# One buffer made 128 bytes longer and two small ones moved to the end of SBUF, in a compressed interaction network

## The chip, the cores and the metric

The kernel runs on one core of one Trainium2 chip. The metric is the device time of the whole launch in microseconds (us); the kernel before takes 2071.14 us, the median of 3 runs (2070.71 to 2071.33).

## The reference

The input x has 2048 rows b, 32 fields m and an embedding d of 32. Three layers follow each other; each multiplies every channel of h with every field of x, elementwise in d, and contracts the products with a weight.

```python
h = x
for i, (W, b) in enumerate(zip(Ws, bs)):
    O, H = W.shape[0], h.shape[1]
    z = jnp.einsum('bhd,bmd,ohm->bod', h, x, W.reshape(O, H, F))
    z = jax.nn.relu(z + b[None, :, None])
    if i < n_layers - 1:
        half = O // 2
        h, direct = (z[:, :half, :], z[:, half:, :])
    else:
        direct = z
    directs.append(direct)
return jnp.sum(jnp.concatenate(directs, axis=1), axis=-1)
```

Layers 0 and 1 have 128 outputs (64 go on as h, 64 are summed over d), layer 2 has one. The output is 2048 x 129, in float32.

## The kernel before, in words

The rows are cut into 128 chunks of 16 rows; a chunk has 16 x 32 = 512 columns. A slab is 4 chunks. The input is first copied in DRAM into `x_chunks`, from where it is loaded in several arrangements: `x4` (L214), `xlo` (L218), `xhi` (L222), `xa` and `xb` (L233), `xq` (L237).

Layer 0 of a chunk: VectorE (DVE) writes four tiles of products, `prod0` (L620), TensorE (PE) contracts them as float32 with `w0T` (L404) and adds a tile `prod16r` with two float32r weights, `w16h` and `w16l` (L406, L407). ScalarE (ACT) writes the result with bias and relu to `direct` (L490).

Layer 1, the main work: the 64 channels of h are needed in two arrangements, held in the PSUM banks `ha` and `hb`. `ha` is copied by ACT from `direct` (L497). `hb` has the channels spread in another order over the partitions. SyncE (SP) issues three DMAs from `direct` to the SBUF buffer `hbs` (the spread copy of h, L227), and ACT copies `hbs` to `hb` (L504). There are 16 tiles of products for each chunk. Twelve are written by DVE to `prod1` (L626), four through the PSUM bank `dp` (L635). Each tile is split into a high part in float32r, `prodh`, written by ACT (L478 from `prod1`, two tiles at a time; L484 from `dp`), and a low part, `prodl`, which is the difference, written by GpSimd (POOL, L341, two tiles at a time) or, for `dp`, by DVE (L640). PE then does three matmuls for each tile (L416): `prodh` and `prodl` with `w1Th`, and `prodh` with `w1Tl`, 48 for a chunk.

Layer 2, once a slab: PE contracts `h2` (L425), DVE multiplies with `xq` into `v` (L646), PE sums (L430), ACT applies relu (L523), DVE sums over d into `z2s` (L652), which is stored to DRAM (L241). After the last chunk the stored rows are read back into `z2c` (L309, L311), PE transposes `sums` (L462), DVE and ACT gather the output in `outT`, a view of `prod1` (L706, L586), and one DMA writes it (L314).

Each engine has its own instruction stream, written out by hand in the order in which it runs, with semaphores between them. Every engine works a chunk or two ahead of the one that needs its result.

The buffers in SBUF are allocated one behind the other, in the order of their `sb(...)` lines, each rounded up to a multiple of 32 bytes in each partition. The first 16,384 bytes of a partition are reserved, and four constants of 32 bytes follow, so that `x4` starts at byte 16,512. The lines that matter are L62 to L83 and L95 to L103.

Of the kernel before, what the change touches and what calls it, by code (L numbers as in the profile page):

```python
# [11 lines left out]
P = 128  # L12
# [4 lines left out]
def cin_kernel(nc, r_x, W0, b0, W1, b1, W2, b2, out):  # L17
# [11 lines left out]
    C = 512  # L29
    CB = C // D  # L30
# [13 lines left out]
    NPROD = 12  # L44
# [7 lines left out]
    with ExitStack() as ctx:  # L52
        def sb(name, shape, dtype=F32):
            return ctx.enter_context(nc.sbuf_tensor(name, shape, dtype))
# [14 lines left out]
        prod16 = sb("prod16", [P, C])  # L69
        prod16r = sb("prod16r", [P, C], F32R)  # L70
        WDBL = 3 * F * (2 * F + 1)
        prod1flat = sb("prod1", [P, max(NPROD * C, WDBL)])
        prod1 = prod1flat[:, 0:NPROD * C].rearrange("p (t n) -> p t n", n=C)
        prodh = sb("prodh", [P, 2 * NT, C], F32R)
        prodl = sb("prodl", [P, 2 * NT, C], F32R)
# [2 lines left out]
        h2 = sb("h2", [P, 2, C])  # L78
        v = sb("v", [P, C])
        z2 = v[0:BUFS, :]  # L80
        z2s = sb("z2s", [P, CB])
        z2c = sb("z2c", [P, CB])
        sums = sb("sums", [P, B])  # L83

        w0raw = h2[:, :, :].rearrange("p a n -> p (a n)")
# [15 lines left out]
        small = sb("biases_and_qsel", [P, 7])  # L101
        b0s, b1s, b2s = (small[:, n:n + 1] for n in range(3))
        ident = sb("ident", [P, P])  # L103
        qsel = small[:, 3:7]

        z0 = ps("z0", [P, C])
# [624 lines left out]
```

## Time and profile before

| | |
|---|---|
| median of 3 runs | 2071.14 us |
| the profiled execution, its own time | 2071.62 us |
| its span, from the first to the last instruction | 2069.7 us |
| PE busy | 2021.9 us (98%) |
| DVE busy | 1929.7 us (93%) |
| POOL busy | 1899.2 us (92%) |
| ACT busy | 1653.1 us (80%) |
| DMA queue of SP, share of the 16 engines | 80.7% |
| mean granted clock of PE, share of full speed | 0.994 |

Matmuls overlap each other in the records, so the mean duration of one is longer than the time from its start to the next one's start. The chain of waits gives the latter. An engine's idle time matters only where the chain of waits passes through it.

### The profile page before, as it was taken

Reading aid. Unit: us, or ns where it says so; the run is one execution under the profiler, and the core shown is the slowest. Engines: PE = TensorE matmul, PEld = TensorE weight load, DVE = VectorE, ACT = ScalarE, POOL = GpSimd, SP = SyncE. Lnnn points to the kernel's source line nnn. Section 1 sums busy time; section 2 is a strip of 40 time slices with the busy share of each in tenths; the row PEclk is TensorE's granted clock in tenths of the full one; section 3 lists DMA queues with packets and bytes.
Section 4 is the critical chain, followed back from the end, with each engine's and each line's share of the span. In section 5 each row is a group of like instructions: output and inputs, shape, how many; then the busy total and the mean of one; then the engine's idle time right before and its main releaser. Section 6 shows DMA issues by size and latency. Waiting matters only on the chain.

```text
span 2069.7 us, 31929 instructions
## 1 busy us (share of the span) xinstructions
PE 2021.9 (98%) x7656; PEld 1411.7 (68%) x7656; DVE 1929.7 (93%) x1879; ACT 1653.1 (80%) x2250; POOL 1899.2 (92%) x844
## 2 busy tenths in 40 slices
PE   3899999999999999999999999999999999999998
PEld 1676777677777667766767766777776777776675
DVE  4999999999999999999999999999999999999996
ACT  2888888888888888888888888888888888888885
POOL 0999999999999999999999999999999999999996
PEclk9899999999999999999999999999999999999999
DMA  8889878888888888887888788788788888888861
GB/s 202 181 184 201 184 178 195 194 181 196 184 185 187 194 188 188 183 192 185 189 199 185 177 196 189 183 199 184 179 195 193 184 194 183 187 186 193 186 156 34
DMA packets 286063, 380.48 MB, mean 184 GB/s; under 512 B 107552, under 2 KB 107552, under 8 KB 285792
## 3 DMA queue, kind: packets, MB, share of 16 engines
q1 hardware_dynamic: 285136, 378.72, 80.7%
q10 hardware_dynamic: 912, 1.59, 0.2%
q8 instruction: 6, 0.10, 0.0%
q14 instruction: 9, 0.07, 0.0%
HBM read 345.53 MB, written 17.84 MB: 176 GB/s over the span
## 4 chain that ended last, share of the span: by engine, by line
PE 96%; SPq 1%; POOL 1%; DMA 1%; ACT 0%; issue 0%; DVE 0%; POOLq 0%; DVEq 0%; ACTq 0%
PE z L416 69%; PE z L404 21%; PE uz L425 2%; PE uz L430 1%; PE z L407 1%; PE z L406 1%; POOL prodl L341 1%; DMA x_chunks<-in_r_x_dram 1%; SPq L214 0%; SPq L207 0%; SPq L218 0%; DMA hbs<-direct 0%; ACT prodh L478 0%; SPq L233 0%; POOLq L52 0%
## 5 line engine op out<-in xcount | busy, mean ns | idle before, releaser
L341 POOL TENSOR_TENSOR prodl<-prod,prodh 128x1024 fp32r<-128x1024 f32 x768 | 1818.3, 2406 | 126.4 <-ACT prodh L478 124.0
L478 ACT CAST prodh<-prod 128x1024 fp32r<-128x1024 f32 x768 | 800.8, 1047 | 179.8 <-PE z L416 85.9
L416 PE MATMUL z<-prodh,w1Th 128*128 128x512 f32 x2048 | 816.4, 399 | 15.4 <-POOL prodl L341 15.4
L416 PE MATMUL z<-prodh,w1Tl 128*128 128x512 f32 x2048 | 810.0, 396 | 0.0
L416 PE MATMUL z<-prodl,w1Th 128*128 128x512 f32 x2048 | 808.8, 395 | 0.0
L416 PEld LDWEIGHTS z<-prodh,w1Th 128*128 128x128 f32 x2048 | 385.7, 188 | 157.2 <-issue 54.0
L404 PE MATMUL z<-prod,w0T 128*128 128x512 f32 x1024 | 465.0, 597 | 7.4 <-DVE prod L620 6.0
L416 PEld LDWEIGHTS z<-prodh,w1Tl 128*128 128x128 f32 x2048 | 385.4, 188 | 92.1
L416 PEld LDWEIGHTS z<-prodl,w1Th 128*128 128x128 f32 x2048 | 386.0, 188 | 89.5
L640 DVE TENSOR_TENSOR prodl<-dp,prodh 128x512 fp32r<-128x512 f32 x512 | 349.7, 683 | 75.0 <-ACT prodh L484 74.9
L484 ACT CAST prodh<-dp 128x512 fp32r<-128x512 f32 x512 | 299.5, 585 | 132.2 <-DVE dp L635 101.1
L404 PEld LDWEIGHTS z<-prod,w0T 128*128 128x128 f32 x1024 | 195.5, 191 | 206.5 <-issue 193.3
L620 DVE TENSOR_TENSOR prod<-xps,xlo 128x2048 f32<-128x2048 f32 x128 | 292.2, 2283 | 12.2 <-ACT xps L471 10.8
L626 DVE TENSOR_TENSOR prod<-hb,xhi 128x2048 f32<-128x2048 f32 x128 | 291.9, 2280 | 0.0
L626 DVE TENSOR_TENSOR prod<-ha,xhi 128x2048 f32<-128x2048 f32 x128 | 291.8, 2280 | 0.0
L635 DVE TENSOR_TENSOR dp<-hb,xlo 128x512 f32<-128x512 f32 x256 | 179.1, 700 | 8.8
L635 DVE TENSOR_TENSOR dp<-ha,xlo 128x512 f32<-128x512 f32 x256 | 177.8, 695 | 4.9 <-ACT ha L497 0.5
L626 DVE TENSOR_TENSOR prod<-hb,xlo 128x1024 f32<-128x1024 f32 x128 | 155.4, 1214 | 0.0
L626 DVE TENSOR_TENSOR prod<-ha,xlo 128x1024 f32<-128x1024 f32 x128 | 155.2, 1213 | 0.0
L497 ACT COPY ha<-direct 64x512 f32<-64x512 f32 x256 | 149.6, 584 | 4.7
L490 ACT ACTIVATE direct<-z,biases_and_qsel 128x512 f32<-128x512 f32 x128 | 88.2, 689 | 32.6 <-PE z L407 28.5
L406 PE MATMUL z<-prod16r,w16h 128*128 128x512 f32 x128 | 101.5, 793 | 0.5 <-POOL prod16r L336 0.5
(58 smaller groups left out, 795.7 us busy)
## 6 DMA issues: line engine op xcount, KB each, us to landing
xlo<-x_chunks SPq DMA_DIRECT2D x512, 256.0 KB, 6.3
xhi<-x_chunks SPq DMA_DIRECT2D x512, 256.0 KB, 4.2
x<-x_chunks SPq DMA_DIRECT2D x512, 64.0 KB, 1.9
hbs<-direct SPq DMA_DIRECT2D x256, 64.0 KB, 2.0
hbs<-direct SPq DMA_DIRECT2D x128, 128.0 KB, 2.3
x_chunks<-in_r_x_dram SPq DMA_DIRECT2D x132, 64.0 KB, 2.4
xa<-x_chunks SPq DMA_DIRECT2D x64, 128.0 KB, 4.9
xb<-x_chunks SPq DMA_DIRECT2D x64, 128.0 KB, 4.4
```

Source lines behind the costliest of these rows:

```text
L341: nc.gpsimd.tensor_tensor(prodl[:, part(n, j), :], prod1[:, part(n, j), :], prodh[:, part(n, j), :].bitcast(F32), ALU.subtract).then_inc(s ...
L404: nc.tensor.matmul(z0[:, :], w0T[:, t, :], prod0[:, t, :], start=(t == 0), stop=False)
L406: nc.tensor.matmul(z0[:, :], w16h[:, k, :], prod16r[:, :], start=False, stop=False)
L416: mm = nc.tensor.matmul(z, w, p, start=first and t == FIRST[n] and m == 0, stop=last and t == FIRST[n] + COUNT[n] - 1 and m == len(passes) ...
L478: nc.scalar.copy(prodh[:, part(n, j), :], prod1[:, part(n, j), :]).then_inc(s_hi[n], 1)
L484: nc.scalar.copy(prodh[:, FIRST[n], :], dp[:, :]).then_inc(s_dh, 1)
L490: nc.scalar.activation(direct[:, k, :], z0[:, :], RELU, bias=b0s[:, :]).then_inc(s_r0, 1)
L497: last = nc.scalar.copy(h1[0][H * half:H * half + H, :], direct[H:O, k, :])
L620: nc.vector.tensor_tensor(prod0[:, :, :], xps[:, :].unsqueeze(1).broadcast_to([P, T0, C]), xlo[:, k, :, :], ALU.mult).then_inc(s_p0, 1)
L626: nc.vector.tensor_tensor(prod1[:, tiles(n), :], h1[SIDE[n]][:, :].unsqueeze(1).broadcast_to([P, COUNT[n], C]), x_of(n, k), ALU.mult).then ...
L635: nc.vector.tensor_tensor(dp[:, :], h1[SIDE[n]][:, :], xlo[:, k, TILE0[n], :], ALU.mult).then_inc(s_dp, 1)
L640: nc.vector.tensor_tensor(prodl[:, FIRST[n], :], dp[:, :], prodh[:, FIRST[n], :].bitcast(F32), ALU.subtract).then_inc(s_lo[n], 1)
```

## The change

`prod1` grows from 6,240 to 6,272 elements for each partition, from 24,960 to 25,088 bytes, which is 49 x 512. `z2s` and `z2c`, 64 bytes each, are allocated behind `ident` rather than behind `v`. No instruction, wait or DMA is added, removed or moved in any stream.

```diff
-        prod1flat = sb("prod1", [P, max(NPROD * C, WDBL)])
+        prod1flat = sb("prod1", [P, -(-WDBL // P) * P])
...
         z2 = v[0:BUFS, :]
-        z2s = sb("z2s", [P, CB])
-        z2c = sb("z2c", [P, CB])
         sums = sb("sums", [P, B])
...
         ident = sb("ident", [P, P])
+        z2s = sb("z2s", [P, CB])
+        z2c = sb("z2c", [P, CB])
```

The byte addresses in a partition, those of before from the built program, those of after by adding up:

| buffers | before | mod 512 | after | mod 512 |
|---|---|---|---|---|
| `x4`, `xlo`, `xhi`, `xq`, `prod0`, `xa`, `xb`, `prod16`, `prod16r` | 16512 to 84096 | 128 | the same | 128 |
| `prod1` | 86144 | 128 | 86144 | 128 |
| `prodh` | 111104 | 0 | 111232 | 128 |
| `prodl` | 143872 | 0 | 144000 | 128 |
| `direct` | 176640 | 0 | 176768 | 128 |
| `hbs` | 184832 | 0 | 184960 | 128 |
| `h2` | 186880 | 0 | 187008 | 128 |
| `v` | 190976 | 0 | 191104 | 128 |
| `z2s` | 193024 | 0 | 224672 | 416 |
| `z2c` | 193088 | 64 | 224736 | 480 |
| `sums`, `w0T`, `w16h`, `w16l`, `w1Th`, `w1Tl`, `w2s` | 193152 to 223872 | 128 | the same | 128 |
| `biases_and_qsel`, `ident` | 224128, 224160 | 384, 416 | the same | 384, 416 |

## Rows read from the trace of the kernel before

**Rows 1.** The page: the chain that ended last, share of the span by engine.
```profile
PE 96%; SPq 1%; POOL 1%; DMA 1%; ACT 0%; issue 0%; DVE 0%; POOLq 0%; DVEq 0%; ACTq 0%
```
**Rows 2.** Busy time by stretch: engines' busy us (x instructions), PEclk, DMA share, GB/s.
```profile
500.00:1000.00 500.00, 500.00 (x1900) 349.38 (x1900) 477.19 (x465) 410.49 (x560) 474.05 (x208) 1.00 0.83 188
...
2030.00:2070.00 40.00, 29.57 (x130) 21.79 (x128) 20.55 (x26) 18.29 (x25) 23.45 (x10) 0.96 0.11 39
```
**Rows 3.** The chain of waits, 1003 to 1042 us: start us, us, what.
```profile
1007.49 0.24 PE z L407
...
1024.90 0.23 PE z L407
1025.14 11.20 PE z L416 x48
```
**Rows 4.** Timeline of the last chunk: start us, us, engine, line, operation.
```profile
2054.01 0.40 PE L416 MATMUL z<-prodh,w1Th 128*128 128x512 f32 x1
...
2057.28 0.40 PE L416 MATMUL z<-prodh,w1Tl 128*128 128x512 f32 x1
```
**Rows 5.** Groups by line and form: busy us, mean ns of one, idle before, releaser.
```profile
L416 PE MATMUL z<-prodl,w1Th 128*128 128x512 f32 x2048 | 808.8, 395 | 0.0
...
L407 PE MATMUL z<-prod16r,w16l 128*128 128x512 f32 x128 | 50.6, 395 | 0.0
```
**Rows 6.** The same view, ACT and DVE groups.
```profile
L640 DVE TENSOR_TENSOR prodl<-dp,prodh 128x512 fp32r<-128x512 f32 x512 | 349.7, 683 | 75.0 <-ACT prodh L484 74.9
L484 ACT CAST prodh<-dp 128x512 fp32r<-128x512 f32 x512 | 299.5, 585 | 132.2 <-DVE dp L635 101.1 <-PE z L416 27.9
...
L471 ACT COPY xps<-x 128x512 f32<-128x512 f32 x128 | 76.2, 596 | 5.0 <-DMA x<-x_chunks 5.0
L504 ACT COPY hb<-hbs 128x512 f32<-128x512 f32 x128 | 75.7, 591 | 16.8 <-DMA hbs<-direct 13.7
...
L696 DVE TENSOR_TENSOR w1Tl<-z,w1Th 128x512 fp32r<-128x512 f32 x4 | 2.7, 686 | 1.5 <-ACT w1Th L574 1.5
L574 ACT CAST w1Th<-z 128x512 fp32r<-128x512 f32 x4 | 2.3, 585 | 6.2 <-PE z L393 6.2
```
**Rows 7.** The same view, POOL groups.
```profile
L341 POOL TENSOR_TENSOR prodl<-prod,prodh 128x1024 fp32r<-128x1024 f32 x768 | 1818.3, 2406 | 126.4 <-ACT prodh L478 124.0
...
L336 POOL TENSOR_TENSOR prod16r<-prod,prod16r 64x512 fp32r<-64x512 f32 x32 | 41.4, 1292 | 3.3 <-ACT prod16r L510 0.9
L331 POOL TENSOR_TENSOR prod<-xa,xb 128x512 f32<-128x512 f32 x32 | 41.0, 1280 | 24.9 <-DMA xb<-x_chunks 24.9
...
L321 POOL MEMSET biases_and_qsel<- 128x4 f32 x1 | 0.1, 101 | 0.0
```
**Rows 8.** DMA issues: operation, count, KB each, median us from issue to landing.
```profile
x<-x_chunks SPq DMA_DIRECT2D x512, 64.0 KB, 1.9
hbs<-direct SPq DMA_DIRECT2D x256, 64.0 KB, 2.0
hbs<-direct SPq DMA_DIRECT2D x128, 128.0 KB, 2.3
```
**Rows 9.** Timeline, 1020 to 1040 us: SP's issue of the spread copy and its reader.
```profile
1026.09 1.83 SPq L227 DMA_DIRECT2D hbs<-direct  x3
...
1033.26 0.59 ACT L504 COPY hb<-hbs 128x512 f32<-128x512 f32 x1
```
**Rows 10.** The chain of waits, pieces of the start and the end.
```profile
43.52 6.68 DMA hbs<-direct
...
52.42 4.69 POOL prodl L341 x2
...
2035.88 14.23 POOL prodl L341 x6
```
**Rows 11.** Timeline after the last chunk.
```profile
2064.63 0.22 ACT L586 COPY prod<-z2c 128x16 f32<-128x16 f32 x1 [2.42 <-DMA z2c<-z2s]
2064.64 0.67 DVE L706 COPY prod<-hb 128x512 f32<-128x512 f32 x1
```

## The prediction

> **What bounds the kernel now.** I read the chain that ended last first: PE holds 96% of the span [rows 1]. The busy time by stretch says the same: in a 500 us stretch PE is busy for 500.00 us, DVE for 477.19 and POOL for 474.05, ACT for 410.49, and the DMA engines for 0.83 of it, with a granted clock of 1.00, the 2.4 GHz level [rows 2]. So between the start and the last chunk the time is the number of matmuls times the distance from one start to the next, and nothing else. The chain of waits gives that distance: 48 matmuls of layer 1 in 11.20 us, 233.3 ns each [rows 3]. The other engines have slack of 500 - 477.19 = 22.8 us (DVE) and 500 - 474.05 = 26.0 us (POOL) in each 500 us. Outside this steady part other work is on the path only at the start and at the end [rows 10, 11].
>
> **What the change really moves.** It has no instruction, no wait and no DMA in it. It changes addresses. By the allocator's order everything up to `prod1` stays, and so does everything from `sums` on, since the 128 bytes that `prod1` gains are those that `z2s` and `z2c` give up. What moves, all by the same 128 bytes, is `prodh`, `prodl`, `direct`, `hbs`, `h2` and `v`. The size of `prod1` becomes a multiple of 512, its address does not: it starts 128 bytes past one, because four constants of 32 bytes lie ahead of `x4`. Before, the 384 odd bytes of `prod1` happened to cancel that, and the six buffers lay at a multiple of 512. After, they lie 128 bytes past one, as all the others do. So the question is whether any reader or writer is slower or faster at 128 than at 0, or with all its operands at the same place in a 512-byte line. The trace of before holds both cases for nearly every operation.
>
> **PE reading `prodh` and `prodl`.** Before, the moving operand lies at 0 and the weights at 128. L407 is the same float32r matmul of 128x512 with its moving operand `prod16r` at 128 and weights at 128, just what L416 will be. Its mean is 395 ns, L416's 395 ns [rows 5], and its pieces of the chain are 0.24 and 0.23 us, against 233.3 ns [rows 3]. I take a change of nothing. The bound is the rounding of the means: each is good to half a ns, so their difference to 1 ns either way, and 2048 x 3 = 6144 matmuls make 6.1 us, up or down. That reading addresses near or far from other traffic matters is spoken against by the end of the kernel: from 2054.01 to 2057.28 us are 14 starts, 233.6 ns each [rows 4], in a stretch in which the DMA share is down to 0.11 [rows 2]. L404 reads buffers that don't move. L425 and L430 read `h2` and `v`, which do, but are 192 instructions; 1 ns each is 0.2 us.
>
> **ACT and DVE.** The cast from PSUM into `prodh` (written at 0) takes 585 ns, the one into `w1Th` (written at 128) 585 ns. DVE's subtraction from PSUM and `prodh` into `prodl` (all at 0) takes 683 ns, the one with `w1Th` and `w1Tl` (at 128) 686 ns. ACT's copy from SBUF to PSUM takes 591 ns from `hbs` (at 0) and 596 ns from `x4` (at 128) [rows 6]. If these 3 and 5 ns were due to the address, DVE would lose 512 x 3 ns = 1.5 us in all and ACT 128 x 5 = 0.6 us. Both are small against DVE's slack of 22.8 us in each 500, so PE's busy time covers them. I take nothing.
>
> **POOL, the one engine whose operands change against each other.** L341 reads `prod1` (128) and `prodh` (0) and writes `prodl` (0); after, all three are at 128. L331 and L336 have all operands at 128 and take 1280 and 1292 ns for 512 elements in each partition, L341 2406 for 1024 [rows 7]. To compare them a fixed part has to be taken off. With 101 ns, the small memset [rows 7], L331 runs at (1280 - 101) / 512 = 2.303 ns an element and L341 at (2406 - 101) / 1024 = 2.251; if that gap is the address, L341 rises to 101 + 1024 x 2.303 = 2459 ns, by 53, and by L336 to 101 + 2 x 1191 = 2483, by 77. With a fixed part of 154 ns (2 x 1280 - 2406) there is no gap, and with 300 ns L341 would fall to 300 + 2 x 980 = 2260, by 146. I take nothing, because 154 is nearest to the only fixed duration in the rows. In the steady part even +77 ns is covered: 208 POOL instructions in 500 us x 77 ns = 16 us of 26.0 us of slack [rows 2]. Where no cover stands is the end: six L341 are 14.23 us of the chain [rows 10], and a few at the start; some eight in all, so +0.6 us at the upper end and -1.2 us at the lower.
>
> **The spread copy of h.** Its source `direct` and its destination `hbs` both move from 0 to 128. A DMA of 64 KB into `x4`, at 128, lands in 1.9 us, one into `hbs`, at 0, in 2.0 us [rows 8], so a destination at 128 costs nothing to be seen; that of a source in SBUF at 128 is not in the trace. I bound it by the worst row, the 2.3 us of the 128 KB copy against 2.0, +0.3 us a copy, and by -0.1 us below. In the steady part it is covered: the three copies are issued by 1026.09 + 1.83 = 1027.92 us and read at 1033.26 [rows 9], 5.3 us later, while landing takes 2.3. Only the first copy is on the path (6.68 us, behind other loads) [rows 10]: +0.3 us at most, and I take nothing. The Trainium skill speaks against the change here ("DMA: Bandwidth & Descriptors", section "How a descriptor splits into AXI transactions"): a piece that doesn't start on a multiple of 256 bytes fetches from the boundary below and pays for the bytes that it doesn't use. By its count a 2,048-byte row would take 8 + 7 x 8 + 4 = 68 beats rather than 64, 6% more, an estimate from that page; on the 6.68 us it would make the sum 0.4 us longer and nothing more, as the rest is covered.
>
> **`z2s` and `z2c`.** `z2s` is stored once a slab, off the path, and `z2c` is read at 2064.63 us by L586, done at 2064.85, while DVE's last copy runs from 2064.64 to 2065.31 and the output waits for both [rows 11]. A landing later by up to 0.46 us costs nothing. I take nothing.
>
> **Sum.** 2071.62 us, the profiled execution's own time (its span of 2069.7 and 1.9 around it), + 0 for PE, ACT, DVE and POOL, + 0 to 0.3 for the first spread copy, gives 2071.6; that execution is 0.5 us above the median of the runs, so 2071.2 for a median. Its own bounds: PE -6.1 and +6.1, POOL -1.2 and +0.6, DMA -0.1 and +0.3. The PE bound comes from rounding alone, and two equal means make the middle of it much likelier than its ends; I halve it and get 2067 to 2075.5.
>
> **Rivals.**
> *POOL becomes the bound* (the other side: slower). Three operands at the same offset in a 512-byte line could make its reads collide more than L331 and L336 show. It decides from 26.0 us / 208 = 125 ns an instruction on. At +200 ns, 208 x 200 = 41.6 us, less 26.0, is 15.6 us in each 500, and 62 us over the four such stretches that the steady part has: 2133 us. For it: L341 is the only group whose operands shift against each other. Against it: L331 and L336 already have all operands at 128, and bound it at 77 ns.
> *The spread copy comes late* (slower). It decides when landing takes over 5.3 us rather than 2.3; at 6.3 us each chunk would lose up to 1.0 us, 128 us in all: 2199 us. Against it: 2.0 us beside 1.9 for a neighbour at 128 [rows 8].
> *The matmuls' distance changes* (faster or slower). 1 ns on each L416 is 6.1 us: 2065 or 2077. If it shrank much, DVE would bind at 477.19 of 500 [rows 2], so four stretches give back 91 us at most and 1980 us is the floor. For it: moving operand and weights are now at the same offset. Against it: L407 has this already and shows the same distance.
> *The change doesn't do what it says.* If it was meant to put the buffers on multiples of 512, it does the reverse, and any gain meant by it is already in the kernel before. That leads to the forecast's time or to the slower rivals, and is why I give slower a little more than faster.
>
> **Chances.** A difference of 0.2% (4.1 us) is about what a measurement of this kernel can tell from none. Forecast, within that: 0.85. POOL the bound 0.03, the spread copy late 0.02, matmuls farther apart 0.04: slower 0.09. Matmuls closer by 1 ns or more: faster 0.06. The range holds the forecast alone, which leaves out less than 2 in 10.
>
> **What would show it.** In the profile after: 48 matmuls of L416 again in 11.15 to 11.20 us in the chain; PE busy 500.00 in 500 us; L341 within 2260 to 2483 ns, most likely 2406; L484 585, L640 683 to 686 and L504 591 to 596 ns; the spread copy landing in 2.0 to 2.3 us; the wait of ACT for it only once, at the start. The forecast is wrong if L416's distance leaves 233.3 ns, if PE waits for POOL in the middle of the run, or if L504 waits for its DMA more than once.

## The result, and the profile after

The changed kernel takes 2037.44 us, the median of 4 runs (2036.12 to 2039.73), against 2071.23 us (2070.71 to 2071.79, 4 runs) of the kernel before on the same chip: a ratio of 0.9838, 95% interval 0.9821 to 0.9855. It is 34 us, 1.6%, faster. The forecast of 2071.2 us, and its range of 2067 to 2075.5, missed. The profiled execution took 2036.63 us with a span of 2034.5.

The page of the changed kernel, its chain by engine and the groups that answer to [rows 1, 5 to 8]:

```profile
PE 1985.2 (98%) x7656; PEld 1408.8 (69%) x7656; DVE 1928.7 (95%) x1879; ACT 1644.3 (81%) x2250; POOL 1898.3 (93%) x844
...
PE 94%; POOL 2%; SPq 1%; DMA 1%; ACT 1%; issue 0%; DVE 0%; POOLq 0%; DVEq 0%; ACTq 0%
...
L341 POOL TENSOR_TENSOR prodl<-prod,prodh 128x1024 fp32r<-128x1024 f32 x768 | 1817.5, 2410 | 92.7 <-ACT prodh L478 90.3
...
L416 PE MATMUL z<-prodl,w1Th 128*128 128x512 f32 x2048 | 797.5, 389 | 0.0
...
L484 ACT CAST prodh<-dp 128x512 fp32r<-128x512 f32 x512 | 300.1, 586 | 141.2 <-DVE dp L635 111.6
L640 DVE TENSOR_TENSOR prodl<-dp,prodh 128x512 fp32r<-128x512 f32 x512 | 349.7, 683 | 53.7 <-ACT prodh L484 49.2
...
hbs<-direct SPq DMA_DIRECT2D x256, 64.0 KB, 2.0
hbs<-direct SPq DMA_DIRECT2D x128, 128.0 KB, 2.3
```

DVE's and POOL's busy time is what it was, to 1 us: 1929.7 and 1928.7, 1899.2 and 1898.3. PE's fell from 2021.9 to 1985.2. Its group L416 with `prodl` has a mean of 389 ns, before 395 [rows 5], and its two other groups of L416 fell from 399 to 394 ns and from 396 to 390. No group of another engine shown here moved by more than 4 ns. By stretch and by group:

```profile
500.00:1000.00 500.00, 500.00 (x1936) 354.61 (x1934) 485.49 (x473) 415.03 (x569) 480.32 (x212) 1.00 0.86 192
...
L407 PE MATMUL z<-prod16r,w16l 128*128 128x512 f32 x128 | 50.6, 395 | 0.0
...
L504 ACT COPY hb<-hbs 128x512 f32<-128x512 f32 x128 | 75.6, 591 | 17.6 <-DMA hbs<-direct 14.5
```

PE is still busy for all of the 500 us, at the same granted clock of 1.00, but gets 1936 matmuls done in them rather than 1900 [rows 2]. The chain of waits of the changed kernel shows which, to be read beside [rows 3]:

```profile
1018.80 3.43 PE z L404 x8
1022.24 0.23 PE z L406
1022.47 0.23 PE z L407
1022.70 10.88 PE z L416 x48
```

The 48 matmuls of layer 1 take 10.88 us, 226.7 ns each from start to start, instead of 11.20 and 233.3. The eight of layer 0 take the same 3.43 us as before. Adding up the start-to-start distances over all records of L416 gives 1449.4 us before and 1414.7 after: 34.7 us less, of a span that is 35.2 us shorter. So all but half a us of the gain is 6144 matmuls that follow each other faster, and the question is why their own instructions, unchanged, do so.

### The profile page after: what moved, and what is told of

It reads as the page before. It is cut to its first block, busy times and chain, and to the rows that moved or that the text cites. A ratio compares the mean times of both kernels' runs of the same rounds, so it can differ in the third digit from the quotient of the medians.

```text
span 2034.5 us, 31929 instructions
## 1 busy us (share of the span) xinstructions
PE 1985.2 (98%) x7656; PEld 1408.8 (69%) x7656; DVE 1928.7 (95%) x1879; ACT 1644.3 (81%) x2250; POOL 1898.3 (93%) x844
## 4 chain that ended last, share of the span: by engine, by line
PE 94%; POOL 2%; SPq 1%; DMA 1%; ACT 1%; issue 0%; DVE 0%; POOLq 0%; DVEq 0%; ACTq 0%
PE z L416 67%; PE z L404 21%; POOL prodl L341 2%; PE uz L425 2%; PE uz L430 2%; PE z L407 1%; PE z L406 1%; DMA x_chunks<-in_r_x_dram 0%; SPq L214 0%; SPq L207 0%; DMA hbs<-direct 0%; SPq L218 0%; ACT prodh L478 0%; SPq L233 0%; POOLq L52 0%
## 5 line engine op out<-in xcount | busy, mean ns | idle before, releaser
L416 PE MATMUL z<-prodh,w1Th 128*128 128x512 f32 x2048 | 806.2, 394 | 17.3 <-POOL prodl L341 17.3
L416 PE MATMUL z<-prodh,w1Tl 128*128 128x512 f32 x2048 | 798.2, 390 | 0.0
L416 PE MATMUL z<-prodl,w1Th 128*128 128x512 f32 x2048 | 797.5, 389 | 0.0
L416 PEld LDWEIGHTS z<-prodh,w1Th 128*128 128x128 f32 x2048 | 384.8, 188 | 148.9 <-issue 55.0
L404 PE MATMUL z<-prod,w0T 128*128 128x512 f32 x1024 | 464.2, 596 | 7.1 <-DVE prod L620 5.6
L416 PEld LDWEIGHTS z<-prodh,w1Tl 128*128 128x128 f32 x2048 | 384.9, 188 | 81.9
L416 PEld LDWEIGHTS z<-prodl,w1Th 128*128 128x128 f32 x2048 | 385.1, 188 | 78.9
L484 ACT CAST prodh<-dp 128x512 fp32r<-128x512 f32 x512 | 300.1, 586 | 141.2 <-DVE dp L635 111.6
L640 DVE TENSOR_TENSOR prodl<-dp,prodh 128x512 fp32r<-128x512 f32 x512 | 349.7, 683 | 53.7 <-ACT prodh L484 49.2
L404 PEld LDWEIGHTS z<-prod,w0T 128*128 128x128 f32 x1024 | 195.0, 191 | 204.2 <-issue 192.6
L406 PE MATMUL z<-prod16r,w16h 128*128 128x512 f32 x128 | 101.2, 791 | 1.1 <-POOL prod16r L336 1.1
```

The lines of the kernel that those rows point to most:

```text
L404: nc.tensor.matmul(z0[:, :], w0T[:, t, :], prod0[:, t, :], start=(t == 0), stop=False)
L406: nc.tensor.matmul(z0[:, :], w16h[:, k, :], prod16r[:, :], start=False, stop=False)
L416: mm = nc.tensor.matmul(z, w, p, start=first and t == FIRST[n] and m == 0, stop=last and t == FIRST[n] + COUNT[n] - 1 and m == len(passes) ...
L484: nc.scalar.copy(prodh[:, FIRST[n], :], dp[:, :]).then_inc(s_dh, 1)
L640: nc.vector.tensor_tensor(prodl[:, FIRST[n], :], dp[:, :], prodh[:, FIRST[n], :].bitcast(F32), ALU.subtract).then_inc(s_lo[n], 1)
```

## The experiments

Except where it says so, each kernel ran once, with a profile. The kernel before, run beside them, took 2072.66, 2069.49 and 2068.48 us in the first three groups and 2071.36 (median of 7, 2069.11 to 2072.83) in the fourth, so a difference of 4 us between two single runs says nothing. Line numbers shift by a few with each added pad: a line with `x48`, and every line with `prodh` or `prodl`, is L416 of the kernel before, and the lines of eight with `w0T` are its L404, whatever number they carry. "At 0" and "at 128" are bytes past a multiple of 512, "stream" is the operand that moves through PE (`prodh`, `prodl`).

**Which of the moved buffers.** e1 moves `prodh` and `prodl` alone, e2 everything else that the change moved.

```diff
+        sb("pad_prodh", [P, 32])
         prodh = sb("prodh", [P, 2 * NT, C], F32R)
         prodl = sb("prodl", [P, 2 * NT, C], F32R)
+        sb("pad_direct", [P, 96])
```

> Kernel before, with prodh and prodl alone moved from 0 to 128 past a multiple of 512 (pads of 128 bytes ahead of prodh and 384 ahead of direct); direct, hbs, h2 and v stay at 0, the weights at 128. Theory M (the place of the matmuls' moving operand decides, by itself or against the weights): about 2037 us, 48 matmuls of L416 in 10.88 us. Theory R (the rest that moved, direct, hbs, h2 and v, decides, through traffic beside PE): about 2071 us, 11.20 us. If both have a part: between.

e2 keeps `prodh` where it is and has a pad of 128 bytes ahead of `direct`; `z2s` and `z2c` stand at the end.

> The complement: prodh and prodl stay at 0; direct, hbs, h2 and v at 128, z2s and z2c at the end. Theory M: about 2071 us, 48 matmuls of L416 in 11.15 to 11.20 us. Theory R: about 2037 us, 10.88 us.

Measured: e1 2037.75 us, e2 2070.98 us. The chain of e1:

```profile
1008.59 10.88 PE z L418 x48
```

and of e2:

```profile
1024.45 11.20 PE z L417 x48
```

Theory M holds: the stream's buffers carry the whole effect. `direct`, `hbs`, `h2`, `v` and the two small buffers carry none, and so neither does the spread copy.

**By itself, or against the weights.** e3 has a pad of 384 bytes ahead of `w1Th` in the kernel before (streams 0, weights 0), e4 the same pad in the changed kernel (streams 128, weights 0).

```diff
+        sb("pad_w1Th", [P, 96])
         w1Th = sb("w1Th", [P, 2 * NT, O], F32R)
```

> Kernel before, with w1Th and w1Tl (and w2s) moved from 128 to 0 (pad of 384 bytes ahead of w1Th); prodh and prodl at 0 as before. Theory D (the offset of the moving operand against the weights decides; equal is fast): about 2037 us, 10.88 us for 48 matmuls. Theory A (the moving operand's own place decides, 128 fast and 0 slow): about 2071 us, 11.20 us.

> Changed kernel, with w1Th and w1Tl (and w2s) moved from 128 to 0; prodh and prodl at 128. Theory D (equal offsets are fast): slow again, about 2071 us, 11.20 us for 48 matmuls. Theory A (the moving operand's own place): about 2037 us, 10.88 us.

Measured: e3 2042.34 us, e4 2070.49 us. The chain of e3:

```profile
1011.23 10.91 PE z L417 x48
```

and of e4:

```profile
1025.26 11.16 PE z L418 x48
```

Theory D holds and A falls. With the kernel before (0, 128: slow) and the changed one (128, 128: fast) this is a full table: equal is fast at either place, unequal slow at either. The place of a buffer alone says nothing. The 5 us by which e3 missed its 2037 are taken up below, with layer 0.

**How far apart, and in which direction.** Five more distances, each by a pad ahead of `w1Th` in the changed kernel. All other buffers of layer 1 stay.

> Changed kernel with w1Th and w1Tl 256 bytes on (384 past a multiple of 512), prodh and prodl at 128. Theory D, period 512 (only equal offsets in a 512-byte line are fast): about 2071 us, 48 matmuls of L416 in some 11.2 us. Theory D, period 256: about 2037 us, 10.88 us.

> Changed kernel with w1Th and w1Tl 64 bytes on (192 past a multiple of 512), prodh and prodl at 128. Theory D with any step: about 2071 us, 11.2 us. Rival (pieces of 128 bytes, so that 64 bytes leave the operands in one): about 2037 us, 10.88 us. Between the two if the price grows with the distance.

> Changed kernel with w1Th and w1Tl 32 bytes on, the smallest step of the allocator. If any difference that is no multiple of 256 costs: about 2071 us, 11.2 us for 48 matmuls. If 32 bytes stay in one piece: 2037 us, 10.88 us. Between: the price grows with the distance (64 gave 2073, so then it is at its height from 64 on).

> Changed kernel with w1Th and w1Tl 192 bytes on, that is 64 below a multiple of 256. By a rule of multiples of 256: about 2071 us, 11.2 us for 48 matmuls. If only weights ahead of the stream (by 64 or 128) cost: 2037 us.

> Changed kernel with w1Th and w1Tl 224 bytes on, 32 below a multiple of 256. +32 gave 2073 us, +64 2073, +192 2052. If the price depends on the distance to the next multiple of 256 alone: 2071 us. If it is milder from above, as +192 hints: 2037 to 2052 us.

Measured, with e4 as 384 and the kernel before as 128. The distance is the mean over the records of two L416 in a row, without those over 260 ns:

| weights, bytes on from the stream, mod 512 | us | start to start, ns |
|---|---|---|
| 0 (changed kernel) | 2037.4 | 227.1 |
| 32 | 2072.7 | 233.4 |
| 64 | 2073.4 | 233.4 |
| 128 (kernel before) | 2071.2 | 232.8 |
| 192 | 2051.5 | 229.2 |
| 224 | 2073.9 | 233.2 |
| 256 | 2034.9 | 227.2 |
| 384 | 2070.5 | 232.4 |

Every distance tried that is no multiple of 256 costs, most of them the full 34 us, already at the allocator's smallest step. 256 costs nothing in its one run, so the period is 256 bytes and not the 512 of the change. The 192 is the odd one, about half the price, and nothing here explains it; the guess that it is milder from above fell with 224. Two of these chains, of the kernel with 256:

```profile
1006.28 10.88 PE z L418 x48
```

and of the kernel with 224:

```profile
1026.83 11.20 PE z L418 x48
```

**Which weights: the matmul's own, or those loaded beside it for the next?** f3 puts `w1Tl` alone at 0 (pad of 384 bytes ahead of it, changed kernel), f4 `prodl` alone (pad of 384 ahead of it in e1's layout, instead of the one ahead of `direct`).

> Changed kernel with w1Tl alone at 0; w1Th, prodh, prodl at 128. Theory L (what collides is the load of the next weights with the streaming operand of the matmul that runs; one load in three is then at another offset): a third of the 34 us back, about 2048 us, and 48 matmuls in 10.99 us. Rival S (a matmul's own stream against its own weights): also one in three, about 2048 us, so the time doesn't part them; the trace does: under L the longer start-to-start is that of the matmul during which w1Tl is loaded, the one with prodl, under S that of the one that uses w1Tl. Rival X (the state is all or nothing): 2037 or 2071 us.

> prodl alone at 0, prodh and both weights at 128 (direct, hbs, h2 and v at 0 as in the kernel before). Theory L and rival S: one stream in three is at another offset than the weights, about 2048 us, 48 matmuls in 10.99 us, and the longer start-to-start is that of the matmul with prodl. Rival X (all or nothing): 2037 or 2071 us.

Measured: 2063.16 and 2061.5 us. One operand in three costs not a third of the 34 us, as L and S both had it, but about three quarters, and X, all or nothing, falls too. In f3 the mean from the start of a matmul to the next start is 227.6 ns after `prodh,w1Th`, 232.4 after `prodl,w1Th` and 234.0 after `prodh,w1Tl`: two of three are long, where L and S each asked for one, and not for the same. In f4 all three are: 231.1, 229.8, 232.8. The one with `prodl`, which both theories had as the long one, is the shortest, so neither describes f4. The groups of f3 show the same order:

```profile
L418 PE MATMUL z<-prodh,w1Tl 128*128 128x512 f32 x2048 | 813.8, 397 | 0.0
L418 PE MATMUL z<-prodl,w1Th 128*128 128x512 f32 x2048 | 811.6, 396 | 0.0
L418 PE MATMUL z<-prodh,w1Th 128*128 128x512 f32 x2048 | 807.1, 394 | 17.1 <-POOL prodl L343 17.1
```

g1 keeps f3's addresses and reorders the six matmuls of two tiles, so that two with `w1Tl` stand together.

> w1Tl alone at 0 as in f3 (w1Th, prodh, prodl at 128), and the matmuls of two tiles reordered: high0*Th0, low0*Th0, high1*Th1, low1*Th1, high0*Tl0, high1*Tl1. Time about 2060 us as f3 (2063). In f3 the start-to-start was 227.6 ns after prodh,w1Th, 232.4 after prodl,w1Th (w1Tl is loaded) and 234.0 after prodh,w1Tl (w1Th is loaded, w1Tl used). Theory L (only the load that runs beside the stream): after low0*Th0 227 ns, after low1*Th1 and after high0*Tl0 232 or more, after high1*Tl1 227. Theory S (own weights count too): after high1*Tl1 also 232 to 234, and low1*Th1 232.

Measured: 2066.69 us. The mean distances of the six places, over all 768 such pairs of tiles: 232.2, 231.3, 229.5, 230.7, 236.5, 234.3 ns. The first three places have equal operands in themselves and in the load beside them, and are long all the same, getting shorter. So a disturbed matmul disturbs those behind it. In 97 of the pairs the first three have 226.7 and the fourth 232.5, as theory L asks; but the sixth, which L has short again, has 240.0 there. Groups this short don't part L from S. h1 makes them longer.

```diff
+                for t in ts:
+                    passes += [(w1Th[:, t, :], prodh[:, t, :]), (w1Th[:, t, :], prodl[:, t, :])]
+                for t in ts:
+                    passes += [(w1Tl[:, t, :], prodh[:, t, :])]
```

> w1Tl alone at 0, the rest of layer 1 at 128; in each unit of up to four tiles first all matmuls with w1Th (high and low products by turns), then all with w1Tl. In the units of four: eight matmuls at equal offsets, then four with the low weights. Theory L: the start-to-start of the eighth (w1Tl is loaded beside it) is already long, 232 ns or more, and that of the last of the four (w1Th loaded beside it) is short again. Theory S: the eighth still has 227 ns, and the four low ones 232 to 241. Time 2045 to 2065 us under both.

> Control: the changed kernel's addresses (all at 128) with the order of h1. If the order of the matmuls doesn't matter: 2037 us, 10.88 us for 48 matmuls, 226.7 ns in every place.

Measured: h1 2064.11 us, h2 2037.27 us with 10.88 us for 48. The timeline of h1, the unit of four tiles ahead of layer 0 (start us, us):

```profile
1029.44 0.39 PE L421 MATMUL z<-prodh,w1Th 128*128 128x512 f32 x1
...
1031.02 0.40 PE L421 MATMUL z<-prodl,w1Th 128*128 128x512 f32 x1
1031.26 1.10 PE L421 MATMUL z<-prodh,w1Tl 128*128 128x512 f32 x4
1032.19 3.60 PE L406 MATMUL z<-prod,w0T 128*128 128x512 f32 x8
```

and the same place in h2:

```profile
1031.41 0.39 PE L420 MATMUL z<-prodh,w1Th 128*128 128x512 f32 x1
...
1033.00 0.39 PE L420 MATMUL z<-prodl,w1Th 128*128 128x512 f32 x1
1033.23 1.07 PE L420 MATMUL z<-prodh,w1Tl 128*128 128x512 f32 x4
1034.13 2.31 PE L405 MATMUL z<-prod,w0T 128*128 128x512 f32 x5
```

In h1 the first seven distances are (1031.02 - 1029.44) / 7 = 226 ns, as short as in h2. The eighth, from 1031.02 to 1031.26, is the first that is long, and its matmul has equal operands; what is new is that `w1Tl` is loaded beside it. Over all 126 such units the sixth and seventh places have 226.7 ns and the eighth 232.5 (232 or more in each one), in h2 226.7. That is the first half of theory L: the load beside a matmul lengthens it. (The rival, that the ninth matmul's own operands delay its start, is answered by e3 below.) Its second half missed: the last of the four low ones, with `w0T` at 128 loaded beside it, was to be short again and has 233.3, in h2 228.3. The place behind the eighth has 240.8, the first with the low weights of its own, and the two after that 232.5 and 230.8. Whether these hold a share of S besides the aftermath isn't settled: in h1's other units of four, which follow the disturbed one with only layer 0's ten matmuls between, eight matmuls at equal offsets vary from 224 to 236 and don't get back to 226.7, while in h2 they do from the second on.

**Layer 0, and the absolute place.** g2 moves layer 0's weights 128 bytes on (pad ahead of `w0T`), and layer 1's 256. h4 puts all streams and weights of layers 0 and 1 at a multiple of 512 (pad of 384 bytes ahead of `x4` in the changed kernel).

> Changed kernel with w0T, w16h, w16l 128 bytes on (256 past a multiple of 512, their streams prod0 and prod16r at 128) and w1Th, w1Tl 256 bytes on, which f1 showed to be as fast as none. If the fp32 matmuls of layer 0 suffer as the float32r ones do: L404 over 429 ns start to start (by 6 ns an instruction, 1024 of them, +6 us), 2041 to 2043 us. If they don't: 3.43 us for the eight, and 2035 to 2038 us.

> All streams and all weights of layers 0 and 1 at a multiple of 512 (a pad of 384 bytes ahead of x4 in the changed kernel). If the difference alone matters: 2036 to 2039 us as the changed kernel, 10.88 us for 48 matmuls; the kernel with only layer 1's operands at 0 took 2042 because layer 0's were 128 off at the seams. If a place at 0 is worse in itself: 2042 us or more.

Measured: g2 2042.02 us. Its chain:

```profile
1009.68 10.93 PE z L419 x48
1020.60 3.44 PE z L407 x8
```

The fp32 matmuls of layer 0 hardly suffer: 429.4 ns from start to start instead of 428.8, which is 0.6 us in all. But layer 1's 48, whose own offsets are fine, take 10.93 us rather than 10.88. e3 had such a mix too (layer 0 at 128, layer 1 at 0), with 10.91 and 2042.34 us. The 48 places of a chunk, from start to start in ns, over the 94 chunks in which nothing stands between them, show where the time goes:

| place | 1 | 2 | 3 | 4 | 5 | 6 | 7 | 8 | 9 to 47 | 48, `w0T` loaded beside it |
|---|---|---|---|---|---|---|---|---|---|---|
| changed kernel, and h4 | 230.8 | 226.7 | 226.7 | 226.7 | 226.7 | 226.7 | 226.7 | 226.7 | 226.7 | 228.3 |
| e3 | 225.8 | 235.8 | 228.4 | 232.5 | 230.9 | 226.7 | 226.7 | 226.7 | 226.7 | 233.3 |
| g2 | 233.3 | 235.8 | 224.2 | 230.8 | 235.9 | 228.3 | 232.5 | 230.8 | 226.7 | 233.3 |

The time is lost just behind layer 0, in five and in eight matmuls, and in the last matmul ahead of it. A chunk of 48 in a row is 21 ns longer in e3 and 39 ns in g2, which over 128 chunks is an estimate of 2.7 and 5.0 us. The last place of e3 also answers a rival that h1 leaves open, that the distance is lengthened by the next matmul's own operands: there the matmul's own stream and weights are equal (both at 0), so are those of the next one (both at 128), and only the loaded `w0T` lies 128 bytes off the running stream. It has 233 or 234 ns in all 126 cases, against 228 or 229 in the changed kernel. h4 takes the mix away: 2038.73 us (2037.29 to 2038.93, 4 runs), ratio 0.9839, 95% interval 0.9823 to 0.9855. That is the changed kernel's time, with its 10.88:

```profile
1009.14 10.88 PE z L418 x48
```

So it makes no difference whether all lie at 0 or all at 128. The seams between the layers account for g2's 5 us and for more than half of e3's; the rest of e3's lies within what two single runs differ by. No kernel here beats the changed one beyond the spread of its runs; f1, at 2034.9 us, has the same 10.88 us.

## Why the prediction was wrong

- **What bounds the kernel, and the arithmetic of addresses**: right. PE was the bound all through, and the six buffers went from 0 to 128. Right also, that the size was rounded and the address went off a multiple of 512, the reverse of what the rounding suggests. Being off a multiple of 512 did no harm, since what counts is the distance to the weights, and those lay at 128 all along: the shift brought the streams in line with them.
- **PE reading `prodh` and `prodl`, a change of nothing**: the step that failed. It took L407, with both operands at 128, for a stand-in of L416 after, because both had 395 ns and 0.23 to 0.24 us [rows 3, 5]. In the changed kernel L407 still has 395 ns and 0.23, while L416 has 389 and 226.7: equal offsets alone didn't make L407 fast. It is one matmul between L406, whose start lies 632 ns earlier, and the first of L416. In the changed kernel and in h4, where everything is equal, its start still lies 233 ns ahead of the next, that next one has 230.8, and only from the second of L416 on is the distance 226.7. So a place right behind layer 0 is longer at equal offsets too, for a reason that stays open, and that L407's 233 matched L416's mean of 232.8 before the change was a coincidence. A single matmul there can't stand for 48 in a row. The bound of 1 ns was the rounding of two means and not the uncertainty of the comparison: the term that the sum put at 0, within 6.1 us, was -34.7 us.
- **The idle end as evidence**: the 233.6 ns with little DMA [rows 4] spoke against other traffic as what sets the distance (from 2054 to 2058 us the DMA share was 0.00), and e2 agrees, as the DMA's buffers carry nothing. It left PE's own second reader, the load of weights, whose address the step gave without asking what it does to the running matmul. The forecast of the matmuls closer had the right reason for it ("now at the same offset") and got 0.06 and a price of 1 ns.
- **A sign that was there**: the work of all 48 matmuls is the same, yet before the change the distances over the records go from 228 to 241 ns, mostly 229, 232, 237 and 238; after, most are 226 or 227. The rows shown ahead of the prediction give only the 11.20 us of one chunk, in which this is averaged away. Uneven steps of even work were something to ask about.
- **ACT and DVE, nothing**: right; L484 585 and 586 ns, L640 683 and 683, L504 591 and 591. The 5 ns between `hbs` and `x4` weren't the address.
- **POOL, nothing, bounds 2260 to 2483 ns**: right, 2406 and 2410. It never became the bound of the steady part, though PE's speed brought it to 480.32 us in 500 and DVE to 485.49.
- **The spread copy, nothing, bounds -0.1 and +0.3 us at the start**: 2.0 and 2.3 us as before [rows 8], one wait of ACT, at the start, as forecast. The bound of its one piece on the path was too narrow: 7.47 us after, 6.68 before. The address doesn't explain it, since that piece goes from 6.67 to 7.52 us in the five kernels with `hbs` at 0 and from 6.03 to 7.97 in the thirteen with it at 128. The rule of the Trainium skill ("DMA: Bandwidth & Descriptors", section "How a descriptor splits into AXI transactions") that a piece off a multiple of 256 bytes pays for bytes it doesn't use, 6% by the estimate worked out from it, can't be seen in these medians, whose steps of 0.1 us are 5%.
- The Trainium skill ("TensorE: Matmul & The Clock Gate", section "Step-by-step: what each phase is for") says that loading the next tile's weights doesn't take read bandwidth from the running matmul. At distances of a multiple of 256 the runs leave room for that; at others they show a cost, 232.5 ns for 226.7 where nothing but the loaded weights' place differed. Here the measurement decides.

## What to carry to other kernels

Where PE bounds a kernel by float32r matmuls in a row, with a weight load beside each, look at the byte addresses of the streams and of the weights: equal mod 256 was worth 1.6% here and costs only padding. Keep all such operands at one offset, the neighbouring layer's too, since a mismatch lives on in the matmuls behind it. And don't take the duration of a single, isolated instruction as the price of a long run of the same form.

## What the runs showed of the hardware

- The start-to-start distance of 128x512 float32r matmuls, with a 128x128 load beside each, was 226.7 ns (48 in 10.88 us) where stream and weights lay at the same offset mod 256, and 232.4 to 233.4 ns on average at five of the six other distances tried (192: 229.2), at a granted clock of 1.00, the 2.4 GHz level.
- The load's own record doesn't tell: its mean is 188 ns in both kernels. Only the distance of the starts does.
- A disturbance outlasts its cause: eight matmuls at equal offsets took 224 to 236 ns each in h1, where a disturbed unit and then layer 0 stood ahead of them, and 226.7 from the second on in the control. In e3 it took five matmuls behind layer 0 to get back to 226.7, in g2 eight.
- A load at another offset is enough: 232.5 ns for 226.7 in h1, and 233.3 for 228.3 in e3, where the matmul's own operands and those of the next one were equal.
- What inside the chip has the period of 256 bytes, why 192 is half as dear, why in f4 the matmul with the one odd operand isn't the longest, and whether a matmul's own weights have a share, stays open.
